# A third norm moved inside the last block with a new order of work, and expert gates computed during the first gated units

**Profiler page.** One profiled execution on the slowest core, in us unless ns is written; L12 is line 12 of the kernel. 1 busy time (PEld: TensorE's weight loads), 2 busy tenths in 40 slices (PEclk: granted clock), 3 DMA queues, 4 the chain that ended last, 5 costly groups with the idle time before them and its releaser, 6 DMA issues. The chain is left out here.

```text
span 481.9 us, 8724 instructions; the slowest of 8 cores (471.3 to 481.9 us)
## 1 busy us (share of the span) xinstructions
PE 428.1 (89%) x3235; PEld 298.8 (62%) x3235; DVE 316.9 (66%) x712; ACT 268.0 (56%) x509; POOL 129.7 (27%) x182
## 2 busy tenths in 40 slices
PE   8999899999899998948998986799679998869985
PEld 8447355544445544336887874599458886548974
DVE  4574377998889993045546657556999446986443
ACT  3563367777677778924434423244467734468522
POOL 3648625155133000024000006000465001751010
PEclk9995579999999999966999995699888999889999
DMA  4331512352431100038500000000000000000000
GB/s 100 107 58 32 110 48 64 81 114 50 96 71 31 40 2 4 0 124 248 158 0 1 2 0 1 1 0 3 0 1 0 2 2 1 0 0 1 2 2 22
DMA packets 15324, 19.02 MB, mean 39 GB/s; under 512 B 7055, under 2 KB 12232, under 8 KB 15282
## 3 DMA queue, kind: packets, MB, share of 16 engines
q1 hardware_dynamic: 11570, 12.06, 9.3%
q0 software_dynamic: 3712, 6.41, 6.4%
HBM read 11.84 MB, written 0.79 MB: 26 GB/s over the span
## 5 line engine op out<-in xcount | busy, mean ns | idle before, releaser
L908 DVE TENSOR_REDUCE a1m_maxima<-a1m_side 128x1 f32<-128x512 f32 (+1 forms) x208 | 126.8, 666 | 30.5 <-PE a1m_side L676 29.9
L850 ACT ACTIVATE a1m_probs<-a1m_score 128x1024 f32<-128x1024 f32 (+1 forms) x104 | 106.3, 1025 | 32.0 <-PE a1m_score L739 31.3
L676 PE MATMUL a1m_side<-a_k,a_q 64*128 64x512 f32 (+1 forms) x256 | 78.4, 431 | 1.3 <-DMA a_k<-a_k_lo 1.3
L739 PE MATMUL a1m_score<-a_q,a_k 64*128 64x256 f32 (+1 forms) x416 | 74.1, 314 | 1.1 <-DMA a_q<-a1m_shift_rows 1.1
L676 PEld LDWEIGHTS a1m_side<-a_k,a_q 64*128 64x128 f32 x256 | 40.4, 196 | 45.1 <-issue 22.0
L770 PE MATMUL a1m_o<-a1m_probs,a_v 128*9 128x256 f32 (+1 forms) x832 | 65.3, 386 | 2.9 <-ACT a1m_oT L857 1.5
L739 PEld LDWEIGHTS a1m_score<-a_q,a_k 64*128 64x128 f32 (+1 forms) x416 | 47.5, 186 | 9.1 <-issue 7.1
L2025 ACT ACTIVATE arena<-e_score,e_bias_s,e_inverse_s 128x128 f32<-128x128 f32 (+1 forms) x64 | 30.2, 506 | 4.7 <-DVE e_bias_s L2152 4.7
L339 POOL DMA_DIRECT2D a_k<-a_k_hi x28 | 14.3, 519 | 67.3 <-ACT a1m_shift_rows L825 61.1
L1798 POOL TENSOR_TENSOR e_inverse_s<-e_norms_s,t_minus_half 128x8 f32<-128x8 f32 x16 | 26.9, 1687 | 18.1 <-DVE e_norms_s L2131 17.6
L1793 POOL TENSOR_TENSOR e_rstd_s<-e_var_s,t_minus_half 128x2 f32<-128x2 f32 x6 | 4.2, 699 | 96.0 <-DVE e_var_s L2058 96.0
(11 more groups left out here) (312 smaller groups left out, 896.7 us busy)
## 6 DMA issues: line engine op xcount, KB each, us to landing
arena<-in_L_ffn_W_dram POOLq DMA_DIRECT2D x16, 128.0 KB, 4.4
m_wqkv<-in_L_ffn_wqkv_dram SPq DMA_DIRECT2D x2, 768.0 KB
a_k<-a_k_hi SPq DMA_DIRECT2D x28, 50.0 KB
a_k<-a_k_hi POOLq DMA_DIRECT2D x28, 50.0 KB, 2.5
a_k<-a_k_lo POOLq DMA_DIRECT2D x28, 50.0 KB, 3.4
a_k<-a_k_lo SPq DMA_DIRECT2D x28, 50.0 KB
m_w<-in_L_ffn_W_dram SPq DMA_DIRECT2D x1, 1364.0 KB, 7.0
a_ctx<-in_ctx_dram SPq DMA_DIRECT2D x2, 576.0 KB
```

Source lines behind the costliest of these rows:

```text
L676: mm = pe.matmul(side[bank][:, j * width:(j + 1) * width], q4[b][rows, h0 // 2 + p, qt * P:(qt + 1) * P], k4[n % SLOTS][rows, p, at:at + w ...
L739: return pe.matmul(score_ps[step % 2][0:n, cols], k4[g % SLOTS][rows, p, t * P:t * P + n], q4[b][rows, h0 // 2 + p, :], start=True, stop=True)
L850: act.activation(probs[step % NPB][0:n, :], score_ps[step % 2][0:n, :], ACT.Exp, scale=float(HD1) ** -0.5).then_inc(probs_done, 1)
L908: dve.tensor_reduce(to, from_, X, ALU.max).then_inc(max_done, 1)
```

**Starting point.**

| what | us |
|---|---|
| time, median of 3 runs | 480.36 (476.79 to 482.16) |
| the profiled execution's own time | 483.66 |
| its span, slowest core (core 1) | 481.9 |
| its span, core 0 | 472.1 |
| spans of the 8 cores | 471.3 to 481.9 |
| PE busy, slowest core | 428.1 (89%) |
| VectorE busy, slowest core | 316.9 (66%) |
| ScalarE busy, slowest core | 268.0 (56%) |
| GpSimd busy, slowest core | 129.7 (27%) |

**Reference program.**

```python
x = x + tanh(g_xattn[0]) * L0_xattn(layernorm(x), ctx_768)     # stage one
x = x + tanh(g_ffn[0])   * L0_ffn(layernorm(x))                # 8 experts, the best 2 of each token
x = x + tanh(g_xattn[1]) * L1_xattn(layernorm(x), ctx_768)     # one head over 1601 keys
x = x + tanh(g_ffn[1])   * L1_ffn(layernorm(x))                # 2 layers, local attention and GELU

# L0_ffn
gate_logits = einsum('bsd,ed->bse', x, Wg)
top_v, top_i = top_k(gate_logits, 2)
gating = softmax(where(mask(top_i), gate_logits, -inf))
hidden = silu(einsum('bsd,ehd->bseh', x, W1)) * einsum('bsd,ehd->bseh', x, W2)   # h = 341
out = einsum('bsed,bse->bsd', einsum('bseh,edh->bsed', hidden, W3), gating)

# L1_xattn
weights = softmax((image @ Wq + bq) @ (text @ Wk + bk).T / sqrt(128))
attended = weights @ (text @ Wv + bv)
```

**Change tried.** The gate weights Wg are loaded already turned, by a transfer of single elements at the end of the kernel's first loads; TensorE no longer turns them. The first unit's first matmul waits for the high part of x only. The four first weight jobs stay ahead of the units and the other two move behind units 0 and 1. The steps that choose the experts are cut in three and stand on VectorE behind the products of units 0, 1 and 3; the exponential is a power on GpSimd. One Silu on one column is issued at the start of the block.

The third norm's block is gone: its work (norm statistics L3, normalising X3, turning XT, folding the weights WT and WF, turning the contexts TF with copies FH and low parts FL, queries QK) are units of the last block's lists, by sequence. The row of ones of the context now comes out of the turn itself, since the context's rows carry a column of ones; this column gives the denominator in the values' matmul, and the sums during the exponential are gone. All four lists are new: units of the two layers begin earlier among those of the cross attention, seven of the eight scalings of keys (KM) go from VectorE to GpSimd, GpSimd takes 11 of the 16 sums of rotated halves (SM), before 8, and some copies out of PSUM change between ScalarE and VectorE.

```diff
+        self.wgT, self.wg_in = ctx.enter_context(nc.sbuf_tensor("gate_weights_T", [P, NE], F32)), nc.alloc_semaphore("wg_in")
...
+        sp.dma_start(k.wgT[:], k.dram["L0_ffn_Wg"].rearrange("e d -> d e"), allow_slow_non_contiguous=True).then_inc(k.wg_in, 16)
...
-    FIRST_JOBS, EARLY_JOBS = 4, 6
+    FIRST_JOBS = 4
...
+            act.activation(self.warm[:], self.k.gates[:, 0:1], ACT.Silu)
...
         def gpsimd(pool):
             for e in range(NE):
-                pool.memset(rank[:, e:e + 1], float(NE - e)).then_inc(ranked, 1)
-                pool.wait_ge(ranked, e + 1)
+                pool.memset(self.rank[:, e:e + 1], float(NE - e)).then_inc(self.ranked, 1)
+                pool.wait_ge(self.ranked, e + 1)
+            pool.memset(self.base[:], float(np.e)).then_inc(self.ranked, 1)
 
         def tensor(pe):
-            pe.wait_ge(self.wg_in, 16)
-            pe.transpose(wg_ps, self.wg[:], k.ident[0:NE, 0:NE]).then_inc(turned_done, 1)
-            self.turn(pe, self.FIRST_JOBS)
-            pe.wait_ge(wgT_done, 1)
+            pe.wait_ge(k.wg_in, 16)
+            pe.wait_ge(*self.emptied(2))
             pe.wait_ge(*normed)
             for t in range(NT):
-                mm = pe.matmul(logit_ps[:, t * NE:(t + 1) * NE], k.xnT[:, t * P:(t + 1) * P], wgT[:], start=True, stop=True)
-            mm.then_inc(logits_done, 1)
-            for n in range(self.FIRST_JOBS + 1, self.EARLY_JOBS):
-                self.turn(pe, n)
+                mm = pe.matmul(self.logit_ps[:, t * NE:(t + 1) * NE], k.xnT[:, t * P:(t + 1) * P], k.wgT[:], start=True, stop=True)
+            mm.then_inc(self.logits_done, 1)
 
         def scalar(act):
             act.wait_ge(*normed)
-            act.copy(xT[0][:], k.xnT[:]).then_inc(x_hi_done, 1)
-            for n in range(self.FIRST_JOBS, self.EARLY_JOBS):
-                self.copy_out(act, n)
-            act.wait_ge(diff_done, 1)
-            act.activation(e2[:], diff[:], ACT.Exp).then_inc(e2_done, 1)
+            act.copy(xT[0][:], k.xnT[:]).then_inc(self.x_hi_done, 1)
+
+        def meanwhile(dve):
+            for n in range(2):
+                self.low(dve, n)
 
         def vector(dve):
-            steps = [0]
-
-            def link(ins):
-
-                steps[0] += 1
-                ins.then_inc(step, 1)
-                dve.wait_ge(step, steps[0])
-
-            for n in range(self.FIRST_JOBS):
+            for n in range(2, self.FIRST_JOBS):
                 self.low(dve, n)
-            dve.wait_ge(turned_done, 1)
-            dve.tensor_copy(wgT[:], wg_ps).then_inc(wgT_done, 1)
-            dve.wait_ge(x_hi_done, 1)
+            dve.wait_ge(self.x_hi_done, 1)
             dve.tensor_tensor(xT[1][:], k.xnT[:], xT[0][:].bitcast(F32), ALU.subtract).then_inc(self.x_lo_done, 1)
-            dve.wait_ge(logits_done, 1)
-            dve.wait_ge(ranked, NE)
-            dve.tensor_copy(logits[:], logit_ps.rearrange("p (t e) -> p t e", e=NE)).then_inc(self.logits_out, 1)
+
+        return {"gpsimd": gpsimd, "tensor": tensor, "scalar": scalar, "vector": vector, "meanwhile": meanwhile}
+
+    def link(self, dve, ins):
+
+        self.steps += 1
+        ins.then_inc(self.step, 1)
+        dve.wait_ge(self.step, self.steps)
+
+    @staticmethod
+    def wide(a):
+        return a.unsqueeze(2).broadcast_to([P, NT, NE])
+
+    def pick(self, dve, i):
+
+        if i == 0:
+            dve.wait_ge(self.logits_done, 1)
+            dve.wait_ge(self.ranked, NE + 1)
+            dve.tensor_copy(self.logits[:], self.logit_ps.rearrange("p (t e) -> p t e", e=NE)).then_inc(self.logits_out, 1)
             dve.wait_ge(self.logits_out, 1)
-            ranks = rank[:].unsqueeze(1).broadcast_to([P, NT, NE])
-            for i, l in ((0, logits), (1, rest)):
-                link(dve.tensor_reduce(best[i][:], l[:], X, ALU.max))
-                link(dve.tensor_tensor(same[:], l[:], wide(best[i][:]), ALU.is_equal))
-                link(dve.tensor_tensor(key[:], same[:], ranks, ALU.mult))
-                link(dve.tensor_reduce(top[:], key[:], X, ALU.max))
-                link(dve.tensor_tensor(picked[i][:], key[:], wide(top[:]), ALU.is_equal))
-                if i == 0:
-                    link(dve.scalar_tensor_tensor(out=rest[:], in0=picked[0][:], scalar=FAR, in1=logits[:], op0=ALU.mult, op1=ALU.add))
-            dve.tensor_tensor(diff[:], best[1][:], best[0][:], ALU.subtract).then_inc(diff_done, 1)
-            dve.wait_ge(e2_done, 1)
-            link(dve.tensor_scalar(den[:], e2[:], 1.0, None, ALU.add))
-            link(dve.reciprocal(g1[:], den[:]))
-            link(dve.tensor_scalar(g1[:], g1[:], k.gates[:, 2:3], None, ALU.mult))
-            link(dve.tensor_tensor(g2[:], e2[:], g1[:], ALU.mult))
-            dve.tensor_tensor(same[:], picked[0][:], wide(g1[:]), ALU.mult)
-            link(dve.tensor_tensor(key[:], picked[1][:], wide(g2[:]), ALU.mult))
-            link(dve.tensor_tensor(gate[:], same[:], key[:], ALU.add))
-
-        return {"gpsimd": gpsimd, "tensor": tensor, "scalar": scalar, "vector": vector}
+        else:
+            self.link(dve, dve.scalar_tensor_tensor(out=self.rest[:], in0=self.picked[0][:], scalar=FAR, in1=self.logits[:], op0=ALU.mult, op1=ALU.add))
+        l, ranks = (self.logits, self.rest)[i], self.rank[:].unsqueeze(1).broadcast_to([P, NT, NE])
+        self.link(dve, dve.tensor_reduce(self.best[i][:], l[:], X, ALU.max))
+        self.link(dve, dve.tensor_tensor(self.same[:], l[:], self.wide(self.best[i][:]), ALU.is_equal))
+        self.link(dve, dve.tensor_tensor(self.key[:], self.same[:], ranks, ALU.mult))
+        self.link(dve, dve.tensor_reduce(self.top[:], self.key[:], X, ALU.max))
+        self.link(dve, dve.tensor_tensor(self.picked[i][:], self.key[:], self.wide(self.top[:]), ALU.is_equal))
+        if i == 1:
+            dve.tensor_tensor(self.diff[:], self.best[1][:], self.best[0][:], ALU.subtract).then_inc(self.diff_done, 1)
...
+    def weigh(self, dve):
+
+        e2, den, g1, g2 = self.e2, self.den, self.g1, self.g2
+        dve.wait_ge(self.e2_done, 1)
+        self.link(dve, dve.tensor_scalar(den[:], e2[:], 1.0, None, ALU.add))
...
                 if u == 0:
-                    pe.wait_ge(self.x_lo_done, 1)
-                    pe.wait_ge(self.logits_out, 1)
+                    pe.wait_ge(self.x_hi_done, 1)
...
+                    if u == 0:
+                        pe.wait_ge(self.x_lo_done, 1)
...
+                    pe.wait_ge(self.logits_out, 1)
...
+                if u < 2:
+                    self.pick(dve, u)
+                elif u == 3:
+                    self.weigh(dve)
...
+        def gpsimd(pool):
+
+            pool.wait_ge(self.ranked, NE + 1)
+            pool.wait_ge(self.diff_done, 1)
+            pool.tensor_tensor(self.e2[:], self.base[:], self.diff[:], ALU.pow).then_inc(self.e2_done, 1)
...
-        placed = Sequence(0, k, w, own(s, 0))
+        seqs = [Sequence(i, k, w, own(s, i)) for i in range(B)]
+        seqs[0].make_room(k, own(s, 0))
         with ExitStack() as inner:
 
             three = Scope(nc, inner, "a3", cleared=False)
             f.make_room(three)
-            layer_norm(k, "ln3", before=f.first_columns, beside=f.folded_queries)
             a = Attention(k, f, three, s)
-        seqs = [placed, Sequence(1, k, w, own(s, 1))]
+        seqs[1].make_room(k, own(s, 1))
         work = [s.ps(f"work{i}", [P, BANK]) for i in range(RING)]
         score = [s.ps(f"score{i}", [P, 2 * BANK]) for i in range(B)]
...
@@ TENSOR_ORDER @@
-    SC.0.0 SC.0.1 SC.0.2 SC.0.3 SC.1.0 TW.0.0:0 SC.1.1 TW.0.1:1 SC.1.2 VA.0.0:2 SC.1.3 TW.0.2:3 VA.0.1 TW.0.3:0 VA.0.2 SC.2.0 VA.0.3 SC.2.1 TW.1.0:1
...
+    WT:0 TF.0.0:1 TF.0.1:2 TF.0.2:3 WF:0 XT.0:0 TF.0.3:1 QK.0:0 TF.1.0:2 XT.1:3 SC.0.0 SC.0.1 SC.0.2 SC.0.3 QK.1:0 TF.1.1:1 TF.1.2:3 TF.1.3:2 SC.1.0
+    TW.0.0:0 SC.1.1 TW.0.1:1 SC.1.2 TW.0.2:0 TW.0.3:1 VA.0.0:3 SC.1.3 VA.0.1 VA.0.2 TW.1.0:1 TW.1.1:2 SC.2.0 SC.2.1 SC.2.2 TW.1.2:0 TW.1.3:1 SC.2.3
+    VA.0.3 VA.1.0:2 VA.1.1 OE.0:1 VA.1.2 VA.1.3 Y.0:0 SC.3.0 OE.1:3 TW.2.0:1 TW.2.1:2 Y.1:0 TW.2.2:3 VA.2.0:1 VA.2.1 SC.3.1 SC.3.2 A0.0.0:2 SC.3.3
+    TW.2.3:0 VA.2.2 VA.2.3 TW.3.0:3 P.0.0.0:0 TW.3.1:2 TW.3.2:1 VA.3.0:3 P.0.0.1:2 VA.3.1 P.0.0.2:0 VA.3.2 TW.3.3:1 P.0.0.5:2 VA.3.3 OE.2:1 TK.0.0.0:0
+    Y.2:2 OE.3:1 P.0.0.3:3 Y.3:0 TQ.0.0.0:2 P.0.0.4:1 S.0.0.0 A0.0.1:0 TK.0.0.1:2 TQ.0.0.1:1 P.0.1.0:3 P.0.1.1:0 P.0.1.5:1 PT.0.0.1:2 S.0.0.1
...
@@ VECTOR_ORDER @@
-    MT.0.0 MT.0.1 MT.0.2 MT.0.3 MB.0 MT.1.0 EV.0.0 DN.0 MT.1.1 MT.1.2 MT.1.3 MB.1 EV.0.2 MT.2.0 DN.1 MT.2.1 EV.1.0 OR.0 MT.2.2 MT.2.3 MB.2 AX.0 EV.1.2
...
+    L3.0 L3.1 X3.0 FL.0.0 X3.1 FL.0.1 FL.0.2 QL.0 FL.0.3 FL.1.0 MT.0.0 MT.0.1 MT.0.2 MT.0.3 MB.0 QL.1 FL.1.1 MT.1.0 EV.0.0 MT.1.1 FL.1.2 MT.1.2 FL.1.3
+    EV.0.2 MT.1.3 MB.1 EV.1.0 MT.2.0 MT.2.1 MT.2.2 EV.1.2 OR.0 MT.2.3 MB.2 OR.1 AX.0 MT.3.0 EV.2.0 AX.1 L4.0 EV.2.2 X4.0 MT.3.1 MT.3.2 MT.3.3 MB.3
```

(161 more changed lines are left out.)

288 lines of the change are left out of this document (129 added, 159 removed).

**Estimate beforehand.** The prediction saw three limits: PE waiting at the experts' start, the path from third norm to first scores, and VectorE in the first projections. 3.5 + 5 + 2 = 10.5 us off 480.36 gave 470 us, range 463 to 477.

**After the run.** The edit saved 6.0% of the run time.

The changed kernel takes 451.24 us (median of 4 runs, 447.78 to 453.14); the kernel before, beside it, 480.36 us (476.79 to 482.16). The ratio is 0.9402 (95% interval 0.9354 to 0.9450): 29 us less, almost three times what was forecast.

The account below looks back on a forecast made before the run.

Parts of the forecast that it names:

- the first term: Start of the experts' block: turned gate weights, early table load and later choice of experts save 3.5 us net.
- the second: Third norm's statistics to first scores: 14.3 us become 7 to 8, one barrier goes; net 5 us saved.
- the third: First projections of both layers: starting among the cross attention and seven key scalings on GpSimd save about 2 us.
- what comes back: Stretch behind the first scores: second context's turns, copies and low parts share busy PE, returning 1.5 to 2 us.
- The feared price: Stage one: the element-wise load of the gate weights delays its queries, part of the way to 485 us.
- The way to a slower kernel: GpSimd late for turned keys in both layers, PE gaps lowering its clock, gate load delaying stage one's queries: 485 us.

**Why the prediction was wrong.**

Forecast were 470 us (463 to 477) as the sum of three savings: 3.5 us from the gates, 5 us from the fused norm and 2 us from the first projections of the two layers. Measured were 451.24 us, a ratio of 0.9402. Direction and the first term held; the second was about half of what was measured, and the third is where most of the gain lies. By the stretches of the trace, as medians over the cores, the three are worth 4.2, 10.3 and 17.4 us.

**Main cause: the new order of work of the last block.** With the fused norm and all semaphores of the change, but the old four lists behind the turned contexts, the kernel took 465.16 and 468.40 us (ratio 0.9746). The cross attention and layer 0 took 104.4 us there and 98.1 in the changed kernel, layer 1 72.8 and 61.7: 17.4 us come from the lists and the split of work over the engines that is part of them. With the old lists in layer 1 alone, that layer went back to 73.1 us on its own.

**The step that failed: the size of the term for the projections.** The prediction read that VectorE is busy 16.61 of 17 us where layer 0 begins, and gave starting the projections among the cross attention and seven scalings moved to GpSimd together 2 us over both layers, less than the 4.8 us that seven scalings of 0.68 us take on VectorE. It looked at a stretch that is full and did not price the stretches that are not. In the 14.1 us between layer 0's last normalised output (attention's output times the reciprocal of its denominator) and layer 1's first rotated product (the projection times the rotation table) VectorE was busy only 7.6 us in the kernel before:

```profile
382.60:396.70 14.10, 11.87 (x71) 9.57 (x70) 7.62 (x25) 7.15 (x13) 0.70 (x1) 1.00 0.01 2
```

In the stretch behind, VectorE is the busiest engine (29.0 of 30.1 us in the changed kernel), and the new lists let it begin that stretch sooner: 8.4 us after that output instead of 14.0, on every core. The prediction did name the early start, but put nearly nothing on it.

- With only the seven scalings put back on VectorE the kernel took 451.12 and 452.41 us, no more than the changed kernel within its spread; the two stretches grew by 4.5 us, in part with the clock.
- With only layer 0's units held behind the cross attention it took 456.29 us, 5.0 us more: the cross attention got 3.0 us shorter and layer 0 8.0 us longer. With the old lists the two were 6.3 us longer than in the changed kernel.
- With only layer 1's units held behind layer 0 it took 471.33 us, 20 us more, with 14.3 us of them in that layer's own stretch (76.0 us), more than all that the new lists gain there. From layer 0's last normalised output to the first product of layer 1 passed 19.6 us, against 8.4 in the changed kernel and 14.0 before.

So ahead of layer 1 the early start is nearly all of the lists' gain, and in layer 1 it is the largest part. There the old lists had some of it already: their first product came 5.8 us ahead of layer 0's last sum, that of the new lists comes 8.9 us ahead. Against the kernel with the old lists, the way to the first product is 5.6 us shorter (14.0 to 8.4 us), the way from there to the last normalised output of layer 1 about 4 us (53.5 to 54.7 us on its cores, for 49.4 to 50.2) and the end 0.9 us (20.4 to 19.5 us). The middle part mixes the scalings (0.6 to 2.1 us), the order inside the layer and the clock (mean 0.94 to 0.97, for 0.97 to 1.00), and no run parts these. With layer 1 held back, 11.2 us of its 14.3 lay ahead of the first product. Behind it the layer took 2.8 us more on the six cores where the clock was 0.87, and 1.0 us more on the two where it was 0.93. So the lower clock that came with the longer wait has a share in that price, and no run gave the one without the other.

**The fused norm: right in its path, wrong in what comes back.** From the norm's statistics to the first scores 7 to 8 us were estimated and 6.8 us measured on core 0 (14.3 before). The first scores were to come about 7 us earlier; from the experts' last sum on they came 7.9 us earlier in the kernel with old lists than in the one with only the gates changed (7.7 for 15.6). For the second context's turns, copies and low parts, now behind the first scores, 1.5 to 2 us were to come back because PE was busy 30.14 of 32 us. Instead cross attention and layer 0 got 2.4 us shorter (106.8 to 104.4). PE was not full of work there but partly slow: on core 0 the granted clock was 0.86 of full speed in the 36.1 us of the cross attention before, and PE was busy 33.98 us with 220 matmuls; with the norm fused the clock was 0.96, and 233 matmuls took 33.04 us. A busy share near one hid room. The cores of a single kernel say the same: with only the gates changed, this cross attention took 37.2 to 37.4 us where the clock was 0.83 and 34.0 to 34.1 us where it was 0.95. With the norm fused it was 0.96 to 1.00 on all eight. That the block's end with its idle PE, now gone, had lowered the clock is a reading of the traces and not a run of its own. The Trainium skill, "TensorE: Matmul & The Clock Gate", section "What's actually happening", says that a monitor of PE's recent activity sets the clock; the traces agree, 0.66 in the third norm's block before, where PE was busy 8.3 of 15 us and once idle for 4.0 us, and 1.00 in the stretch that took its place, where it was busy 4.0 of 6.8 us and idle for 3.0 us at most. This term was about 10 us instead of 5 by the stages (7.9 and 2.4 us). The ratios of whole runs, 0.9891 with the gates alone and 0.9746 with the norm as well, make it 7 us, with intervals wide enough for both.

**The gates: right, and a little too small.** Foreseen were a first gated matmul 3 us sooner and 3.5 us in all. With that part alone the time from the second norm to the first product fell from 15.6 to 10.8 us and 0.6 us came back in the units behind, 4.2 us net; the ratio 0.9891 (0.9760 to 1.0021) by itself would not settle it. The Silu table load now lies at the block's start and the chain of choices between the first products. The feared price, stage one slowed by the load of single elements, does not show (202.5 us before, 202.9 after, 199.9 to 202.4 in the six other kernels that have this load).

**The way to a slower kernel,** 485 us, supposed that GpSimd's longer list would come late for the keys. GpSimd is busy 23.6 us of the 30.1 in which layer 1's projections are made, and a scaling takes it 1.04 us where VectorE needs 0.69; still, taking the scalings off it again gained nothing (451.12 and 452.41 us).

**What to carry to other kernels.**

Where one engine is the limit at the start of a stage and half idle at the end of the stage ahead of it, price the idle end too. Here the next stage's first product came 5.6 us sooner, more than the whole forecast for that part of the change (2 us). Before giving an order of work a small number, cut the trace at the boundaries and read each engine's busy time from the last result of one stage to the first of the next. A busy PE with a granted clock under one is not full, so work moved into such a stretch may cost nothing once the gap ahead of it is closed. And compare stretches core by core with their clocks beside them: the same list of matmuls took 34.0 us on one core and 37.4 us on another.

**What the runs showed of the hardware.**

Part of the third norm's block was a collision that the prediction overlooked. Its four normalisations, from SBUF to SBUF, took 4.49 us in the kernel before, and the same four in the second norm 1.12 us. The difference beside them is GpSimd filling single context rows of 1601 elements. Timeline of the kernel before, core 0:

```profile
202.00 1.12 DVE L144 TENSOR_SCALAR ln_xn<-x_tokens,ln_mean,ln_rstd 128x128 f32<-128x128 f32 x4 [1.24 <-POOL ln_rstd L165]
...
280.83 4.49 DVE L144 TENSOR_SCALAR ln_xn<-x_tokens,ln_mean,ln_rstd 128x128 f32<-128x128 f32 x4
280.86 1.43 POOL L1373 MEMSET a_ctxT_lo<- 1x1601 f32 x1
...
282.23 1.43 POOL L1373 MEMSET a_ctxT_hi<- 1x1601 f32 x1
...
283.60 1.58 POOL L1373 MEMSET a_ctxT_lo<- 1x1601 f32 x1
```

One by one these normalisations took 1351 to 2904 ns, with spans that overlap; in the changed kernel, where the row of ones comes out of the turn and no such fill runs, each takes 335 to 345 ns. That VectorE's instruction is held up by the fills was not isolated by a run, only read from the overlap. The changed kernel has such an overlap in another place: two normalisations of the fourth norm, from SBUF to SBUF as well, took 2.03 us beside a scaling and a sum on GpSimd (1.04 and 1.26 us), and the two others of that norm 0.60 us. The Trainium skill, "GPSIMD Engine Reference", section "Specifications", says that GpSimd shares its SBUF interfaces with VectorE, with contention for instructions of VectorE in a two-port mode or with two SBUF inputs. The overlap agrees with that and cost 3.4 us on this norm's path (4.49 for 1.12 us), if the normalisation, which has one SBUF tensor as input, ran in such a mode; no row shows the mode.
